# Attention behind its head as 64-row matmuls: PV, projections and transposes in lower and upper halves that change banks within each step

### What does this kernel compute?

```python
xn = _layernorm(x)
q = (xn @ wq_w.T + wq_b).reshape(B, T, H, Dh)      # H = 16 heads, Dh = 64
k = (xn @ wk_w.T + wk_b).reshape(B, T, H, Dh)
v = (xn @ wv_w.T + wv_b).reshape(B, T, H, Dh)
scores = jnp.einsum('bthd,bshd->bhts', q, k) * scale
attn = jax.nn.softmax(jnp.where(key_mask, scores, -jnp.inf), axis=-1)
att_out = jnp.einsum('bhts,bshd->bthd', attn, v).reshape(B, T, C) @ wo_w.T + wo_b
h = bit_linear(xn, w1)                # activations to 8 bits, weights to -1, 0, 1; 1024 -> 4096
h = silu(depthwise_conv1d(h))         # 3 taps along the tokens
x = x + att_out + bit_linear(h, w2)   # 4096 -> 1024
```

### What was edited?

From step 10 to the fourth last, every matmul of attention works on 64 of the array's 128 rows, as the scores always did. A projection, transpose or PV matmul of 128 rows becomes two of 64 rows, a lower and an upper half. In one phase the lower half writes one PSUM bank while the upper half writes the other; in the next phase they change banks, so that each bank gets both. PV of a step is spread over two steps, one turn in each; a group of PV matmuls (one or more turns) stands between two phases of pieces, and semaphores order the two halves' writes to one bank. Matmuls of PV and of projections thus double in number, their columns stay. V projections behind the first quarter of heads are made for two token tiles at a time, in both halves of one bank. The plan of the pieces is new: they are placed by nanoseconds against a step of 925 ns, in which PV of one turn counts 123 ns, against latest steps. PV of the first four steps behind a normalization waits until the fourth. Seven buffers hold probabilities, where five did. The buffer z8 moves to another place, and a wait in front of its first use goes.

```diff
B0 = 20.0
 W1CH = 32
 W2CH = 32
-NP = 5
+NP = 7
 NB1 = 4
 
 
@@ -105,6 +105,8 @@
     A = att.enter_context
     xnT = A(nc.sbuf_tensor("xnT", [128, NCH * 2048], BF16))
     xnTv = xnT.ap().rearrange("p (c t) -> p c t", c=NCH)
+    g_z8 = nc.sbuf_tensor("z8", [128, 4 * 1024], FP8); z8 = g_z8.__enter__()
+    g_z8.__exit__(None, None, None)
...
+    evac_us = {"k": 0.75, "q": 0.75, "v": 0.9, "t": 0.75, "x": 0.65, "m": 1.0}
+    norm_us, step_us = 1.3, 0.92
+
+    n_half = {"k": 8, "q": 8, "v": 16, "t": 1, "x": 1, "m": 1}
+    half_ns = {"k": 216, "q": 216, "v": 109, "t": 118, "x": 118, "m": 60}
+    scores_ns, pv_ns = 216, 123
+    FULL = NSTEP - 4
+    pv_turn = {}
+
+    pv_at = {i: [] for i in range(HS, NSTEP + 1)}
+    for g in range(HS - 1, NSTEP):
+        if g >= FULL:
+            pv_at[g + 1].append((g, None))
+            continue
+        first = g + 1
+        if g >= NT and g % NT < 4:
+            first = g - g % NT + 4
+        pv_turn[g] = first % 2
+        for i in (first, first + 1):
+            pv_at[i].append((g, i % 2))
+    pv_groups, pv_done, pv_before, piece_turn = HS - 1, {g: g + 1 for g in range(HS - 1)}, {}, {}
+    for i in range(HS, NSTEP + 1):
+        pv_before[i], piece_turn[i] = pv_groups, pv_groups % 2
+        pv_at[i].sort(key=lambda e: e[0])
+        pv_groups += 1 if pv_at[i] else 0
+        for g, turn in pv_at[i]:
+            pv_done[g] = pv_groups
+
...
+    def place_jobs(limit_ns):
+        pieces = {i: ([], []) for i in range(NSTEP)}
+        wait_list = sorted(earliest, key=lambda jb: latest[jb])
+        free_at, cur, left, misses = [HS + 2, HS + 2], [None, None], [None, None], []
         for step in range(HS, NSTEP):
...
+            room = limit_ns[step] - scores_ns - pv_ns * len(pv_at[step]) + 8
+            for b in range(2):
...
+            for b in sorted((b for b in range(2) if cur[b]), key=lambda b: latest[cur[b]]):
+                job = cur[b]
+                cost, total = half_ns[job[0]], n_half[job[0]]
+                while True:
+                    options = []
+                    for phase in range(2 if pv_at[step] else 1):
+                        half = (piece_turn[step] + b + phase) % 2
+                        if left[b][half]:
+                            length = max(used[phase][b] + cost, used[phase][1 - b])
+                            length += max(used[1 - phase])
+                            if length <= room:
+                                options.append((length, -left[b][half], phase, half))
+                    if not options:
+                        break
+                    _, _, phase, half = min(options)
+                    lanes[phase].append((used[phase][b], half, job, total - left[b][half]))
+                    used[phase][b] += cost
+                    left[b][half] -= 1
+                if not any(left[b]):
+                    if step > latest[job]:
+                        misses.append(latest[job])
+                    phase = 1 if any(e[2] == job for e in lanes[1]) else 0
+                    n = max(n for n, e in enumerate(lanes[phase]) if e[2] == job)
+                    lanes[phase][n] += ("last",)
+                    cur[b], free_at[b] = None, step + 2
...
+    def place_evenly():
+        limit_ns = [925] * NSTEP
+        while True:
+            pieces, misses = place_jobs(limit_ns)
+            if not misses:
+                return pieces
+            i = max(i for i in range(HS, min(misses) + 1) if limit_ns[i] == 925)
+            limit_ns[i] = 1115
...
-    pv_at = {i: [] for i in range(HS, NSTEP + 1)}
-    for g in range(HS - 1, NSTEP):
-        late = {0: 2, 1: 1, 2: 1}.get(g % NT, 0)
-        pv_at[g + 1 + late].append(g)
...
-                s.wait_ge(sem("p_pv"), i - NP + 1)
+                s.wait_ge(sem("p_pv"), pv_done[i - NP])
...
+        def project(job, p, rows, start, stop):
+            kind, a, b = job
             ps = slot(job)
             if kind == "k":
-                if p == 0:
-                    t.wait_ge(sem(f"wk_l{a % 2}"), 16 * (a // 2 + 1))
-                    if a == 0:
-                        t.wait_ge(sem("ln_e"), 8 * (b + 1))
...
+            if b == 0:
+                ti, c, ps = a, p, ps[:, 0:256]
+            else:
+                ti, c = 2 * a + p % 2, p // 2
+                ps = ps[:, (p % 2) * 256:(p % 2 + 1) * 256]
+            o = b * 2048 + c * 256
+            return t.matmul(ps, xnTv[rows, c, ti * 128:(ti + 1) * 128], wv_sb[rows, o:o + 256],
+                            start=start, stop=stop, skip_group_check=True)
+
...
+        def half_piece(job, half, p, last):
+            kind, a, b = job
+            ps = slot(job)
+            first = first_half[job] == (half, p)
+            if first:
+                job_ready(job)
+            rows = slice(64 * half, 64 * half + 64)
+            if kind in "kqv":
+                mm = project(job, p, rows, first, last)
+            elif kind == "m":
+                mm = t.matmul(ps[:, 0:2], ones128[rows, :], tiny[rows, 2:4],
+                              start=first, stop=last)
+            else:
                 for j in range(4):
-                    mm = t.matmul(ps[:, j * 128:(j + 1) * 128], cnv[:, a % 2, j, :], identb[:],
+                    if kind == "t":
+                        lhs = cnv[rows, a % 2, j, :]
+                    else:
+                        o = (a % 2) * 1024 + (4 * b + j) * 128
+                        lhs = qbuf[rows, o:o + 128]
+                    o = j * 128 + 64 * half
+                    mm = t.matmul(ps[:, o:o + 64], lhs, identb[rows, rows],
                                   start=True, stop=True)
-            elif kind == "x":
-                t.wait_ge(sem("xq_w"), a + 1)
-                for j in range(4):
-                    o = (a % 2) * 1024 + (4 * b + j) * 128
-                    mm = t.matmul(ps[:, j * 128:(j + 1) * 128], qbuf[:, o:o + 128], identb[:],
-                                  start=True, stop=True)
-            else:
-                t.wait_ge(sem("ws_r"), 1)
-                mm = t.matmul(ps[:, 0:2], ones128[:], tiny[:, 2:4], start=True, stop=True)
-            if p == last_piece[kind]:
+            if last:
                 mm.then_inc(sem("pq_pe"), 1)
+            return mm
...
+        def pv_mm(g, hh, qt, rows, start):
+            it, kc = divmod(g, NT)
+            o = (g % NP) * 1024 + hh * 512 + qt * 128
+            return t.matmul(psV[:, hh * 512 + qt * 65:hh * 512 + (qt + 1) * 65],
+                            probs[rows, o:o + 128], v_v[rows, kc, 2 * (it // NQB) + hh, :],
+                            start=start, stop=(kc == NT - 1), skip_group_check=True)
+
...
+        def pv_half(g, turn):
+            first = pv_turn[g] == turn
+            if first:
+                pv_ready(g)
+            for qt in range(4):
+                for hh in range(2):
+                    r = (hh + turn) % 2
+                    mm = pv_mm(g, hh, qt, slice(64 * r, 64 * r + 64),
+                               first and g % NT == 0 and qt == 0)
+            return mm
+
+        def pv_group(i):
+            t.wait_ge(sem("p_pv"), pv_before[i])
+            for g, turn in pv_at[i]:
+                mm = pv(g) if turn is None else pv_half(g, turn)
             mm.then_inc(sem("p_pv"), 1)
+
+        written = [None, None]
+
+        def piece_phase(i, phase):
+            turn = (piece_turn[i] + phase) % 2
+            pieces = step_pieces[i][phase]
+            if not pieces:
+                return
+            if written[1 - turn] is not None:
+                name, count = written[1 - turn]
+                t.wait_ge(sem(name), count)
+                written[1 - turn] = None
+            for job, half, p, last in pieces:
+                mm = half_piece(job, half, p, last)
+            if phase == 1:
+                written[turn] = ("p_s", i + 3)
+            elif pieces[-1][3]:
+                written[turn] = ("pq_pe", jidx[pieces[-1][0]] + 1)
+            else:
+                mm.then_inc(sem("pq_h"), 1)
+                written[turn] = ("pq_h", inc("pq_h"))
 
         for i in range(NT + 1):
             if i < NT:
                 tile_transpose(i)
             if i >= 8:
-                pv(i - 8)
+                pv(i - 8).then_inc(sem("p_pv"), 1)
             for job in head_after[i]:
-                for p in range(8):
-                    piece(job, p)
+                whole_job(job)
             if i >= 6:
                 scores(i - 6)
         for i in range(HS, NSTEP):
             if i + 1 < NSTEP:
                 scores(i + 1)
-            for job, p in step_pieces[i]:
-                piece(job, p)
-            for g in pv_at[i]:
-                pv(g)
-        for g in pv_at[NSTEP]:
-            pv(g)
+            piece_phase(i, 0)
+            if pv_at[i]:
+                pv_group(i)
+            piece_phase(i, 1)
+        pv_group(NSTEP)
...
+                for m in range(1 if b == 0 else 2):
```

(151 more changed lines are left out.)

48 lines of the change are left out of this document (11 added, 37 removed).

### Where does the old version spend its time?

How to read it: one execution, slowest core, us unless ns; L and a number is a source line. 1 busy time by engine, 2 the same in 40 slices (tenths; PEclk the granted TensorE clock), 3 DMA queues, 4 the chain that set the end, 5 groups by cost and what they waited for, 6 DMA issues and landing times.

```text
span 1125.6 us, 28290 instructions; the slowest of 8 cores (1120.3 to 1125.6 us)
## 1 busy us (share of the span) xinstructions
PE 1059.7 (94%) x9138; PEld 555.4 (49%) x9138; DVE 847.7 (75%) x1311; ACT 815.0 (72%) x1142; POOL 239.6 (21%) x262
## 2 busy tenths in 40 slices
PE   2799999999999999999879999899999999999998
PEld 1455565555565555555544444444444444444443
DVE  5648888898848888888616878777777777778766
ACT  3789999899999999999995666466666665557100
POOL 3400000000000000000120222343424332432684
PEclk9999999999999999999999999999999999999999
DMA  8777668676626868666662554484444544453362
GB/s 221 204 130 183 179 185 210 181 201 186 185 50 177 197 171 199 194 189 201 150 152 85 158 181 146 147 241 114 149 142 149 152 149 150 144 152 110 111 188 93
DMA packets 84059, 183.05 MB, mean 163 GB/s; under 512 B 24816, under 2 KB 28944, under 8 KB 83920
## 3 DMA queue, kind: packets, MB, share of 16 engines
q1 hardware_dynamic: 79248, 172.52, 52.4%
q0 software_dynamic: 4240, 8.69, 5.7%
q10 hardware_dynamic: 432, 0.04, 0.0%
HBM read 164.44 MB, written 25.17 MB: 168 GB/s over the span
## 4 chain that ended last, share of the span: by engine, by line
PE 78%; ACT 8%; DVE 6%; issue 5%; DMA 2%; POOL 1%; SPq 0%; DVEq 0%; ACTq 0%; POOLq 0%
PE psC L930 17%; PE psA L948 16%; PE psS L514 11%; PE psV L531 8%; ACT probs L417 6%; PE psQ L470 5%; PE psQ L461 5%; PE psQ L477 5%; PE psA L916 5%; PE psC L948 2%; DMA xhead<-x 1%; DVE amw L1095 1%; PE psQ L489 1%; PE psQ L483 1%; PE psS L445 1%
## 5 line engine op out<-in xcount | busy, mean ns | idle before, releaser
L417 ACT ACTIVATE probs<-psS 128x1024 bf16<-128x1024 f32 x512 | 497.5, 1031 | 34.3 <-PE psS L514 21.4
L930 PE MATMUL psC<-xqT,w1q_sb 128*128 128x512 bf16 x1024 | 241.0, 379 | 0.0
L948 PE MATMUL psA<-w2q_sb,hq 128*128 128x512 fp8e4 x896 | 212.6, 379 | 8.2 <-DVE hq L1121 8.1
L834 POOL TENSOR_TENSOR h_act<-h_act,shb_sb 128x512 f32<-128x512 f32 x128 | 165.6, 1298 | 228.2 <-DVE hq L1121 197.6
L531 PEld LDWEIGHTS psV<-v_sb,probs 128*128 128x128 bf16 x4096 | 179.7, 97 | 63.8 <-issue 18.2
L514 PE MATMUL psS<-qT,kroll 64*128 64x512 bf16 x1024 | 199.6, 385 | 10.9 <-ACT probs L417 9.7
L531 PE MATMUL psV<-v_sb,probs 128*128 128x65 bf16 x4096 | 200.6, 194 | 1.4 <-ACT probs L417 0.7
L930 PEld LDWEIGHTS psC<-xqT,w1q_sb 128*128 128x128 fp8e4 x1024 | 98.6, 98 | 114.8
L1079 DVE SCALAR_TENSOR_TENSOR u_sb<-psC,cws,u_sb 128x511 f32<-128x511 f32 x128 | 95.8, 749 | 76.9 <-ACT u_sb L859 56.5
L948 PEld LDWEIGHTS psA<-w2q_sb,hq 128*128 128x128 bf16 x896 | 86.9, 98 | 116.0 <-issue 13.5
L853 ACT ACTIVATE u_sb<-psC,edge,cws 128x1 f32<-128x1 f32 x96 | 33.8, 352 | 126.9 <-PE psC L930 126.9
(11 more groups left out here) (105 smaller groups left out, 994.3 us busy)
## 6 DMA issues: line engine op xcount, KB each, us to landing
strm<-w_t SPq DMA_DIRECT2D x128, 512.0 KB, 5.3
w2q_sb<-w2q_stage SPq DMA_DIRECT2D x112, 256.0 KB, 2.7
w1q_sb<-w1q_stage SPq DMA_DIRECT2D x64, 256.0 KB, 3.1
xhead<-x SPq DMA_DIRECT2D x16, 512.0 KB, 7.7
strm<-x SPq DMA_DIRECT2D x16, 512.0 KB, 5.2
xarea<-x SPq DMA_DIRECT2D x16, 512.0 KB, 5.8
res_stage<-xarea SPq DMA_DIRECT2D x16, 512.0 KB, 3.4
xarea<-res_stage SPq DMA_DIRECT2D x16, 512.0 KB, 6.0
```

Of the source, the lines that this page charges most:

```text
L417: s.activation(out=probs[:, (i % NP) * 1024:(i % NP + 1) * 1024], in_=psS[:, b * 1024:(b + 1) * 1024], func=AF.Exp, scale=0.125, bias=-B0) ...
L834: g.tensor_tensor(h_unit(r), h_unit(r), shb_unit(r), OP.mult).then_inc(sem("f_qa"), 1)
L930: mm = t.matmul(mbank(g), w1q_sb[:, o + cc * 256:o + cc * 256 + 128], xqTv[:, cc, tb * 512:tb * 512 + 512], start=(cc == 0), stop=(cc == N ...
L948: return t.matmul(gbank(k, j), hq[:, o:o + 128], w2q_sb[:, w:w + 512], start=(jc == 0), stop=(jc == NJC - 1))
```

### How long did it take before?

| what | before |
|---|---|
| median of 3 runs, us | 1130.65 (1126.77 to 1130.73) |
| the profiled execution's own time, us | 1127.57 |
| its span on the slowest core, us | 1125.6 (cores 1120.3 to 1125.6) |
| TensorE (PE) busy, us | 1059.7 (94%), 9138 matmuls |
| ScalarE (ACT) busy, us | 815.0 (72%) |
| VectorE (DVE) busy, us | 847.7 (75%) |
| exponentials (L417), all 512 | 497.5 us busy, 1031 ns each |
| scores (L514), all 1024 | 199.6 us busy, 385 ns each |
| PV (L531), all 4096 | 200.6 us busy, 194 ns each |
| granted TensorE clock, 40 slices | 9 (90% or more of full speed) in all |
| chain that ended last | PE 78%, ACT 8%, DVE 6%, issue 5% |

### What happened to the run time?

The kernel now needs 9.6% more time.

The changed kernel takes 1236.04 us (median of 4 runs, 1232.66 to 1244.91) against 1128.71 before: a ratio of 1.096, 95% interval 1.090 to 1.103. It is 9.6% slower, where 3% faster had been forecast.

The account below looks back on a forecast made before the run. TensorE was taken to bound attention, with ScalarE the limit after the change. About 472 steps going from 1.017 to 0.945 us save 34 us: 1130 - 34 = 1096 us, range 1080 to 1128.

Parts of the forecast that it names:

- TensorE bounds attention before the change: Attention, 80 to 240 us: PE busy 98%, a step of 1.05 us; from 480 to 560 us a step of 0.93 us.
- ScalarE's own pace: Exponentials running back to back in attention, 65 in 60 us with 0.4 us idle: about 0.92 us each.
- Both changes between 64 and 128 rows: TensorE in each attention step: 0.10 us lost going to 128 rows, some 0.09 us going back; 0.19 us saved.
- The sum over columns: TensorE in attention: concurrent halves stream the same columns in the same time, so only the changes of shape go.
- The step that failed: Heavy stretch of attention: TensorE needs 1.05 - 0.19 = 0.86 us a step, under ScalarE's 0.92, so ScalarE becomes the limit.
- A third of the gain taken off: Attention, 80 to 560 us: 46 us saved at ScalarE's floor, cut to 34 us, a step of 0.945 us.
- double PV groups: PV groups behind a normalization in attention, claimed to fill some steps; one reason for taking off a third, no own size.
- The way to the other side: PV halves start 31 ns apart at best: sixteen take 0.50 us, not 0.25; about 1147 us. Slower by over 0.5%: 0.14.

### Why was the prediction wrong?

**The cause.** The kernel became 107 us slower (1128.7 to 1236.0 us) mainly because TensorE ran out of instructions. Cutting every 128-row matmul into two of 64 rows raised its instructions from 28 to 50 a step (weight loads, matmuls, waits). They arrive in blocks of 256; at the new pace a block lasts 5.65 us (median), and its successor is ready some 5.7 us after its start, 3.3 us until its 16 KB packet starts, 0.96 us of transfer, 1.45 us until TensorE goes on. So TensorE stood at the end of block after block, 57 to 71 us in sum on each core whose records are complete, and its clock was at 1.2 GHz for 58 to 101 us of the run instead of 8 to 16. With each group of four 65-column PV matmuls made one of 260 columns, so 26 instructions a step with the same columns streamed and the same waits, these stops fell to 5 us and the kernel took 1173 us: 63 of the 107 us. With two matmuls of 130 columns (34 instructions a step) it was 1173 us as well, so it is a threshold and no price of each instruction. And when each PV matmul of the kernel before was cut by columns into three, so 59 instructions a step with nothing of the change, stops of 12 to 16 us in sum stood at the same place of each 256 instructions (that kernel's 1308 us have another cause, PV matmuls 25 ns apart).

**The second cause** is in the plan of the pieces. Of 144 times that a PSUM bank was reopened, 103 times its job had ended in the second phase of a step and the next began in the first phase two steps later. TensorE was back after 0.87 us (1.00 on another core), and VectorE had the bank empty only after 1.13 us (1.09 there; 0.93 in the kernel before). In the run of 1173 us TensorE waited 46 us for banks, 42 of them there; the kernel before waited 6 us. With such banks reopened a step later the waits fell to 11 us and the kernel took 1154 us, though its plan was 30 us heavier. That the rule would be worth some 48 us without that weight is an estimate, 18 + 30 us, and was not run.

**What stays open.** The best variant still lies 27 us over the kernel before. Counting waits of TensorE over 0.15 us each, its trace shows 58 us ahead of the scores, for exponentials (23 us in the kernel before), 15 us at semaphores that order the halves' writes to one bank and the PV groups (3 us at PV for the normalization before) and 11 us for banks (6 us before). The largest difference, 35 us ahead of the scores, fits a plan that fills some steps far over ScalarE's 0.92 us and others under it; on the mean that plan asks for 1.019 us a step where the kernel before ran 1.017. No run separates these. Also open is what sets the 3.3 us until a packet starts: in the kernel before with its PV cut in three it was 1.5 us. Nor was the plan tried with both the later banks and an even load.

The points of the prediction:

- *TensorE bounds attention before the change, and ScalarE's own pace is 0.92 us.* The pace is right: in every run exponentials back to back lie 0.90 to 0.92 us apart.
- *Both changes between 64 and 128 rows go, and with them 0.19 us a step.* Right where TensorE runs undisturbed: 0.90 us from scores to scores with two pieces' worth of projection, where it had been 1.11 us. The sum over columns was sound and did not decide the time.
- *The step that failed: TensorE at 0.86 us a step, so the limit moves to ScalarE.* The sum counted columns and changes of shape and left out the supply of instructions, a term put at nothing without a reason. The runs showed 57 to 71 us of stops in its place, a step taking 1.13 to 1.43 us in three stretches of 80 us instead of 0.945, and ScalarE waiting 136 us for scores: the limit never moved to it. The numbers were there: the instruction queue of the kernel before carried 80 packets of 16 KB, one each 9 us in attention, and the change nearly doubled TensorE's instructions. It also took a mean for a plan: a load of 0.86 us doesn't say how soon a bank comes back, and that cost the second part, 46 us of waits in the kernel with 260-column matmuls.
- *A third of the gain taken off, for VectorE with almost no slack and for steps filled by double PV groups.* The plan's part was about right: by its own figures, with 0.92 us as the least, a step of the changed kernel is 0.959 us on the mean, where 0.945 was forecast. VectorE's part, that late evacuations hold pieces, was right too, but it is not VectorE's load that does it. With that load lowered by a fifth (48 instead of 60 us busy in 80) the kernel with 260-column matmuls gained 13 us and lost only 5 of its 46 us of waits for a bank, and neither the kernel before (1125 against 1130 us, one run) nor the changed one (1234 against 1236 us) shows a gain clear of the noise. What counts is the 0.9 to 1.1 us that emptying one bank takes from end to end, beside a plan that leaves no more than that.
- *The way to the other side: half matmuls can't start closer than 31 ns, 1147 us.* The direction was right, the mechanism wrong. Halves start 15 to 19 ns apart, and sixteen take the 0.25 us that eight whole ones took. It was a limit on instructions over some microseconds, not on the next start.

### What carries over to other kernels?

Before a change that cuts work into more and smaller instructions, count the engine's instructions and divide: 256 of them should last clearly longer than the next block needs. Here that was about 6 us in the changed kernel: at 5.65 us a block (50 instructions a step) it stopped, with 130-column matmuls, at 8.2 us a block (34 a step), it hardly did. The sign in a trace is idle "issue" time of an engine at equal distances in its instructions, beside packets on the instruction queue. And where a plan packs work to the nanosecond, look up how late the other engine gives a buffer back: the slack must cover its latency, not its mean load.

### What did the runs show of the hardware?

- Where TensorE stopped at a block's end, it went on 1.45 us after the end of the instruction packet (1.3 to 1.55 for 9 in 10), long after its 0.96 us of transfer. In the changed kernel the packet started later when data traffic was dense: 2.4 us after the block's start (median) where the DMA engines were under 30% busy until then, 4.3 us where they were over 90%. It is no constant: the medians of the cores were 2.9 to 3.3 us in that kernel, 2.3 to 2.6 us with two 130-column matmuls, and 1.4 to 1.6 us in the kernel before with its PV cut by columns in three.
- 128-row matmuls of 22 columns, each with its own weights, start 25 ns apart; 64-row ones of 65 columns, in alternating halves, 16 ns in the median group of sixteen (15 to 19 in the middle half). So pairs of halves cost no more than the whole matmul (31 ns).
- One stop is paid twice: behind the 3.80 us stop the clock was at 1.2 GHz, and a 512-column matmul took 0.58 instead of 0.38 us.
